# Marks first, registers behind them, and three adds spread between the halves of the picks in a graph kernel's sums

### What does this kernel compute?

```python
W_h_i = Wh[src]; W_h_j = Wh[dst]
score = W_h_i @ a1 + W_r_h_i_r @ a2 + W_h_j @ a3
lrelu = jnp.where(score > 0, score, ALPHA * score)
edge_e = jnp.exp(-lrelu)
e_rowsum = jax.ops.segment_sum(edge_e, src, num_segments=N)[:, None]
h_local = jax.ops.segment_sum(edge_e[:, None] * W_h_j, src, num_segments=N) / e_rowsum
```

### What does the change do?

In each step VectorE now makes the marks first, then loads the registers with the accumulators' places, and then caps. The three adds, which stood together at the head of the step, are put ahead of the first three picks, between the two threes, and behind the last. TensorE's program is the same, and so is its wait for the last add.

```diff
-            def score(i, k):
+            def pick_scores(i, k, half):
...
+                dve.wait_ge(b_got[half], g + 1)
+                for c in range(half * GB, (half + 1) * GB):
                     last = v.scalar_tensor_tensor(junk_b[:, c, :], iota_c[:, 0:R], rows_b[:, k, c // QB, c % QB, C_TYPE:ROW],
-                                                  bank[5 + c // GB][:, (c % GB) * R:(c % GB + 1) * R],
+                                                  bank[5 + half][:, (c % GB) * R:(c % GB + 1) * R],
                                                   ALU.is_equal, ALU.mult, accum_out=sel_b[:, p, c:c + 1])
-                    if c == GB - 1:
-                        last.then_inc(b_picked, 1)
-                link(last)
+                if half == 0:
+                    last.then_inc(b_picked, 1)
+                else:
+                    return steps.put(last)
...
-            def add_sums(i, k):
-
-                g = i * KT + k
-                w = entries(ENG.DVE, "s", 1, g * GS, GS, NW - 1)
-                dve.wait_ge(b_sum, g + 1)
-                since(dve, b_added, g)
-                for b in range(GB):
-                    here = acc[:, ds(w[b], 1), :].rearrange("p o c -> p (o c)")
-                    add = v.tensor_tensor(here, here, bank[7][:, b * ACC:(b + 1) * ACC], ALU.add)
-                    if b < GB - 1:
-                        link(add)
-                    else:
-                        add.then_inc(b_added, 1)
+            def windows_of(i, k):
+
+                return entries(ENG.DVE, "s", 1, (i * KT + k) * GS, GS, NW - 1)
+
+            def add_block(w, b):
+
+                here = acc[:, ds(w[b], 1), :].rearrange("p o c -> p (o c)")
+                return v.tensor_tensor(here, here, bank[7][:, b * ACC:(b + 1) * ACC], ALU.add)
...
                 for k in ks:
-                    for d, make in ((ADD, add_sums), (MARK, one_hot), (CAP, cap), (0, score)):
...
+                    adding, scoring = valid(k, ADD), valid(k, 0)
+                    if valid(k, MARK, BESIDE) and (beside or isinstance(i, int)):
+                        one_hot(*place(k, MARK))
+                    if adding:
+                        w = windows_of(*place(k, ADD))
+                    if valid(k, CAP):
+                        cap(*place(k, CAP))
+                    if adding:
+                        to, slot = place(k, ADD)
+                        g = to * KT + slot
+                        dve.wait_ge(b_sum, g + 1)
+                        since(dve, b_added, g)
+                        added = steps.put(add_block(w, 0))
+                    if scoring:
+                        pick_scores(i, k, 0)
+                    if adding:
+                        steps.after(added)
+                        added = steps.put(add_block(w, 1))
+                    if scoring:
+                        picked = pick_scores(i, k, 1)
+                    if adding:
+                        steps.after(added)
+                        add_block(w, 2).then_inc(b_added, 1)
+                    if scoring:
+                        score(i, k, picked)
                     if records and k % 2 == 0:
                         mark_records(ALONE + 1 + i, k // 2)
```

More of the change, by code:

```diff
@@ L1153, in one_hot, with score @@
                                 ALU.is_equal).then_inc(b_one, 1)
-            def score(i, k):
+            def pick_scores(i, k, half):
                 p, g = k % 2, i * KT + k
[L1158 to L1161, removed]
+                if half == 0:
+                    since(dve, b_wg, g - 1)
+                dve.wait_ge(b_got[half], g + 1)
+                for c in range(half * GB, (half + 1) * GB):
                     last = v.scalar_tensor_tensor(junk_b[:, c, :], iota_c[:, 0:R], rows_b[:, k, c // QB, c % QB, C_TYPE:ROW],
-                                                  bank[5 + c // GB][:, (c % GB) * R:(c % GB + 1) * R],
+                                                  bank[5 + half][:, (c % GB) * R:(c % GB + 1) * R],
                                                   ALU.is_equal, ALU.mult, accum_out=sel_b[:, p, c:c + 1])
-                    if c == GB - 1:
-                        last.then_inc(b_picked, 1)
-                link(last)
+                if half == 0:
+                    last.then_inc(b_picked, 1)
+                else:
+                    return steps.put(last)
+            def score(i, k, picked):
+                p, g = k % 2, i * KT + k
+                steps.after(picked)
                 link(v.scalar_tensor_tensor(sc_b[:, p, :], sel_b[:, p, :], c_all[:, 0:1],
@@ L1196, in steps_of, with place, valid @@
                 steps.turn(i, 4 * KT + (3 * HA if records else 0), 1 if beside else BOTH + 1)
+                def place(k, d):
+                    return i + (k + d) // KT, (k + d) % KT
+                def valid(k, d, end=SUMS):
+                    return not isinstance(i, int) or 0 <= i * KT + k + d < end
                 for k in ks:
-                    for d, make in ((ADD, add_sums), (MARK, one_hot), (CAP, cap), (0, score)):
[L1199 to L1205, removed]
+                    adding, scoring = valid(k, ADD), valid(k, 0)
[23 more added lines that the diff above has]
+                        score(i, k, picked)
                     if records and k % 2 == 0:
```

### What did one profiled run look like?

One profiled execution on the slowest core, in us unless ns is written; L12 is line 12 of the kernel. 1 busy time (PEld: TensorE's weight loads), 2 busy tenths in 40 slices (PEclk: granted clock), 3 DMA queues, 4 the chain that ended last, 5 costly groups with the idle time before them and its releaser, 6 DMA issues.

```text
span 2732.3 us, 62766 instructions
## 1 busy us (share of the span) xinstructions
PE 1787.6 (65%) x13921; PEld 1491.5 (55%) x13922; DVE 1685.8 (62%) x6702; ACT 955.0 (35%) x2685; POOL 1968.3 (72%) x2127
## 2 busy tenths in 40 slices
PE   2777654438888888888788577555555555555554
PEld 2555433327777777667677433555555555555554
DVE  6754451118777777777677675556565565565654
ACT  1622212217767777677788675000000000000000
POOL 0777777777777777777899611777777777777774
PEclk8865656559999999999999888777777777777766
DMA  3022222225444444443333345222222222222225
GB/s 88 20 57 66 52 63 53 54 68 133 115 114 116 117 117 112 112 123 104 88 107 105 91 182 212 55 55 54 55 55 54 55 54 54 55 55 54 55 54 80
DMA packets 397064, 226.26 MB, mean 83 GB/s; under 512 B 276854, under 2 KB 362896, under 8 KB 396970
## 3 DMA queue, kind: packets, MB, share of 16 engines
q1 hardware_dynamic: 344490, 119.28, 18.9%
q0 software_dynamic: 52480, 105.88, 14.1%
HBM read 140.75 MB, written 87.57 MB: 84 GB/s over the span
## 4 chain that ended last, share of the span: by engine, by line
PE 27%; issue 23%; DVE 19%; POOL 14%; DMA 6%; DVEq 4%; ACT 4%; SPq 2%; ACTq 0%; POOLq 0%
PE bank L1507 26%; POOL rows_d L750 12%; DMA rows_d<-area,idx_a 5%; DVE xs L1289 5%; DVE onehots L1162 4%; DVE area L1187 3%; ACT onehots L1425 3%; DVE onehots L1281 3%; DVEq L420 2%; POOL work L763 1%; DVEq L1187 1%; DVE cap_b L1177 1%; DVE sc_b L1168 1%; SPq L575 1%; PE bank L1668 1%
## 5 line engine op out<-in xcount | busy, mean ns | idle before, releaser
L750 POOL DMA_INDIRECT rows_d<-area,idx_a x832 | 917.3, 1103 | 261.8 <-issue 251.7
L801 POOL DMA_INDIRECT area<-msg_d,rec_c x808 | 763.8, 945 | 355.5 <-issue 348.2
L1507 PE MATMUL bank<-area,onehots 128*128 128x128 f32 x3232 | 574.5, 355 | 460.1 <-DVE onehots L1281 232.2
L1507 PEld LDWEIGHTS bank<-area,onehots 128*128 128x128 f32 x3232 | 545.8, 265 | 489.4 <-issue 485.3
L1507 PE MATMUL bank<-table,work 128*128 x5736 | 564.8, 229 | 35.2 <-issue 30.4
L1507 PEld LDWEIGHTS bank<-table,work 128*128 128x128 bf16 x5736 | 435.0, 99 | 160.5 <-issue 63.2
L1289 DVE TENSOR_TENSOR xs<-xs,bank 128x256 f32 x808 | 338.0, 418 | 225.7 <-PE bank L1507 109.9
L1425 ACT ACTIVATE onehots<-work,cap_b 128x128 f32<-128x128 bf16 x1080 | 334.8, 392 | 103.9 <-DVE cap_b L1177 98.6
L1507 PE MATMUL bank<-xs,onehots 128*128 128x130 f32 x2160 | 296.3, 289 | 101.0 <-DVE area L1187 100.4
L1281 DVE TENSOR_SCALAR onehots<-table,rel_c 128x256 f32<-128x256 f32 x808 | 248.5, 368 | 145.8 <-PE bank L1507 140.0
L1507 PEld LDWEIGHTS bank<-xs,onehots 128*128 128x128 f32 x2160 | 265.7, 197 | 117.1 <-issue 96.8
(11 more groups left out here) (217 smaller groups left out, 1589.1 us busy)
## 6 DMA issues: line engine op xcount, KB each, us to landing
xs<-rows_d SPq DMA_DIRECT2D x540, 132.0 KB
msg_d<-area SPq DMA_DIRECT2D x49, 512.0 KB, 2.6
rec_a<-rec_d SPq DMA_DIRECT2D x832, 2.5 KB
rows_d<-area,idx_a POOLq DMA_INDIRECT x832
rec_c<-rec_d SPq DMA_DIRECT2D x808, 2.5 KB
area<-msg_d,rec_c POOLq DMA_INDIRECT x808
out_x<-xs SPq DMA_DIRECT2D x1, 3072.0 KB
xs<-in_x SPq DMA_DIRECT2D x6, 448.0 KB, 6.4
```

Source lines behind the costliest of these rows:

```text
L750: nc.gpsimd.indirect_dma_start(out=rows_d[0:E + (PARTS - 1) * TAIL, :], out_offset=bass.IndirectOffsetOnAxis(ap=idx_a[:, j, c:c + 1], axis=0),
L801: nc.gpsimd.indirect_dma_start(out=msg_c[:, g, j, :], out_offset=None, in_=msg_d[:, :], in_offset=bass.IndirectOffsetOnAxis(ap=rec_c[:, g, ...
L1507: return t_.matmul(o, l, r, start=start, stop=stop)
```

### How fast was the old version?

| what | number |
|---|---|
| median of 3 runs | 2728.86 us (2728.35 to 2730.56) |
| the profiled execution's own time, and its span | 2734.13 us, 2732.3 us |
| busy: GpSimd, TensorE, VectorE, ScalarE | 1968.3, 1787.6, 1685.8, 955.0 us |
| one add of sums, 128x130 (x540) | 291 ns; 157.0 us in all |
| idle time of VectorE just ahead of the adds | 159.4 us, 92.9 of it "issue" |
| GpSimd's idle gaps between scatters, 700 to 1250 us | 372 gaps of at most 0.3 us, all "issue": 113.4 us |
| TensorE's longest waits for the adds, 700 to 1250 us | 89 waits, 79.3 us |

### What was expected?

GpSimd was taken to bound both parts before; a new loop of TensorE and VectorE would add 135 us beside the scatters, 100 alone and 5 to 10 for the clock: 2729 + 242 = 2971, say 2970 us, range 2890 to 3050.

### Faster or slower?

Slower: a run takes 6.5% more time than it did.

The changed kernel takes 2908.73 us (median of 4 runs, 2900.34 to 2911.52) against 2728.77 us: ratio 1.0653, 95% interval 1.0629 to 1.0677, or 180 us more. The forecast was 2970 us, in a range of 2890 to 3050.

The account below looks back on a forecast made before the run.

Parts of the forecast that it names:

- GpSimd bounds both parts of the sums before: Sums beside the scatters and alone: GpSimd sets the pace, 11.76 us per pair and 3.77 per group; hidden register loads worth little.
- The loop beside the scatters: Sums beside the scatters: even step about 8.2 us, odd about 5.8 (estimated 0.6 for turned record marks), 14.0 per pair.
- The clock: TensorE: idling more, its granted clock may fall, adding 5 to 10 us.
- 60 pairs beside the scatters: Sums beside the scatters: 2.2 us more for each of 60 pairs of steps, 135 us.
- The loop alone: Sums without scatters: TensorE and VectorE take turns, 5.45 us per group for 3.77; 1.7 us x 60 groups, 100 us.
- The total: Whole kernel: 2729 + 242 = 2971, say 2970 us; slower by over 0.2% at chance 0.91.
- The other side: Both parts: loop never binds, VectorE's shorter step saves some 0.2 us per group alone, 2717 us; faster by over 0.2%: 0.05.

### Why was the prediction right, and where its sizes were off?

The main cause is a loop between two engines. TensorE may overwrite the one bank of weighted sums only when VectorE has made the last of three adds out of it; the change put that add behind six picks, the picks need scores that TensorE makes behind those weighted sums, and TensorE works in order. So the engines took turns. With the three adds put back together ahead of the picks, and all else as changed, the kernel took 2709.86 us; with the last add alone moved in the old order, 2868.28 us; the changed kernel took 2908.73 and the one before 2728.77 (2731.04 beside these two). So the last add alone accounts for 137 us of the 180. The other 40 us or so come with the rest of the new order, nearly all beside the scatters: the second add between the picks, and the cap ahead of the adds, which in odd steps waits for ScalarE (96.0 us in 38 waits from 700 to 1250 us). How they divide was not measured. The Trainium skill, "Trainium Architecture — The Big Picture", Inside one NeuronCore, says that the engines run each by its own instruction stream and meet only in semaphores; the trace agrees, with TensorE idle 1.70 us in each round of the part alone until the semaphore of the add came.

- *GpSimd bounds both parts of the sums before, the one beside the scatters and the one alone, so hiding the register loads brings little by itself.* Right as to the bound: before, it had no gap over 0.3 us between scatters, and alone it was busy for 91.67 of 100 us. In the changed kernel it had gaps of up to 6.1 us, as its input came late. The kernel with marks first and the adds together took 2709.86 us, 21 us less than the 2731.04 of before; what that came from is told below, and the hidden loads were not measured apart.
- *The loop beside the scatters: about 8.2 us for an even and 5.8 us for an odd step, 14.0 us per pair for 11.76.* Measured 8.13 to 8.2 and 5.67 to 5.77 where the clock was full. The even step held, though from the start of the scores to the first pick it took 1.10 us, for the 0.7 that was put in, and other terms were smaller. The odd step came near by luck. Its terms, 5.45 and 0.6, add up to 6.05 and not 5.8, and one link of its path was not in the forecast: VectorE's cap waited 2.02 us for weights that ScalarE makes behind its copy of the turned record marks, and adds and picks stood behind the cap. So the first pick came 1.41 us behind the start of the scores, for 0.60 where nothing but the scores holds it. The difference of 0.8 us, in 51 pairs, is at most some 41 us (an estimate). It came to 14.5 us per pair because two of the four odd steps in eight took 6.7 and 7.15 us.
- *The clock, 5 to 10 us.* Undersized. After some of the waits TensorE ran at 0.50 of its clock, the 1.2 GHz level, and 12 matmuls of weighted sums took 2.94 us for 1.58. The two slow odd steps add about 1.0 + 1.4 = 2.4 us to every four pairs, so some 31 us over the 51 pairs that the loop paced (an estimate: the other slow pieces of those steps are counted with it).
- *60 pairs beside the scatters, 135 us.* The sum held, 138 us measured, but by two errors against each other. From 600 to 700 us GpSimd still made 72 scatters, 70 before, presumably out of work that lay ready; the loop paced only the rest, (1439.6 - 700) / 14.5 = 51 pairs, at 14.5 - 11.76 = 2.74 us each, or 140 us, where 2.2 us had been forecast for each.
- *The loop alone: 5.45 us per group, 100 us.* This is the term that was mis-sized: 4.42 us per group, and 39.7 us. It had been added up from work that did not stand in a loop: 1.58 + 0.50 + 0.96 + 2.16 + 0.25. In the loop the turn began 1.41 us after the weighted sums did; the scores began 0.34 us behind that start, with no gap for registers, and the first pick 0.60 us later; six picks and two adds took 1.92 us, and the hand-over 0.15. Starts overlap the ends of what stands before them, and the pause of 0.26 us between turn and scores and the scores' 1.41 us came from an even step beside the scatters. Alone there is no such pause, and the scores take 0.97 us.
- *The total, 2970 us.* 61 us too high, nearly all of it from the part alone: 100 forecast, 40 measured.
- *The other side: the loop never binds, 2717 us.* It fell with the changed kernel itself. That it was the wait for the bank, and not marks, registers or cap ahead of the adds, shows in the part alone: with two banks for the weighted sums by turns, and VectorE's order unchanged, this part went from 285.6 to 243.5 us (before: 245.9). Beside the scatters a second bank was not tried.

### What carries over to other kernels?

Before an instruction is moved on one engine, look up who waits for its semaphore and what that engine must do, in its own order, before it can feed the first one again: an add of 0.29 us off the path of the bound engine cost 137 us when it was moved behind work that depended on its own release. Follow the way back through every engine on it: here, beside the scatters, it led over ScalarE in every second step. Release a shared buffer as early as the data allow, or give it a second bank. For the length of a new loop, take start-to-start distances, not the sum of durations, and allow for TensorE's clock falling where the loop makes it idle; here two of every eight steps came out 1.0 and 1.4 us longer.

### What did the runs show of the hardware that was not expected?

A scatter that GpSimd issues takes 0.97 us, but longer when it begins while VectorE makes a wide mark. Timeline of the kernel before:

```profile
1246.70 0.97 POOL L750 DMA_INDIRECT rows_d<-area,idx_a  x1 [0.30 <-issue]
1247.69 1.22 DVE L1074 TENSOR_TENSOR work<-iota_cb,rel_a 128x1024 bf16<-128x1024 bf16 x1
1247.97 1.78 POOL L750 DMA_INDIRECT rows_d<-area,idx_a  x1 [0.30 <-issue]
1250.06 0.97 POOL L750 DMA_INDIRECT rows_d<-area,idx_a  x1 [0.30 <-issue]
```

The scatter that began while the mark of 1.22 us ran took 0.81 us longer, and ended 0.84 us behind the mark's end; its neighbours took 0.97. From 700 to 1250 us in this kernel, 126 scatters began while such a mark ran and took 1.57 us on average, 110 of them ending 0.84 to 0.85 us behind the mark's end. The others took 0.97 to 0.98 us, also where a mark began during the scatter. The Trainium skill, "SBUF — State Buffer", SBUF: two separate sides, tells of a port pair that VectorE and GpSimd share, locked for a whole instruction by the one that starts first. VectorE takes it with two SBUF inputs, as these marks have, but only against a GpSimd instruction that reads SBUF. The trace agrees with that where the mark starts first, though no run here took the marks away alone.

Where marks fall against the scatters thus matters when GpSimd is the bound: from 700 to 1250 us a scatter took 1176 ns on average before and 1105 ns in the kernel with marks first and the adds together, which made 386 of them there instead of 372. The time over 0.97 us of those that began while a mark ran fell from 76 to 52 us in that stretch. That is where the part beside the scatters fell from 674.9 to 655.0 us; that the place of the marks is the reason was not tried by itself.
